# Latent attention loop, third quad: transposes, values products and the third key product in another order

## The diff under test

In quad t = 2, TensorE does the fourth group of transposes (number 4) ahead of the values products, and the third key product ahead of the latent values; ScalarE takes the two results in that order, and the semaphores waited for follow it.

```diff
@@ ScalarE, latent_pair @@
                         if t == 2:
-                            take_values(n + 1, 1 - par)
+                            take_key(n + 1, 1 - par, 2)
                     if now:
                         latent_exp(n, t, 2)
                     if ahead:
                         if t == 1:
                             take_key(n + 1, 1 - par, 0)
                         if t == 2:
-                            take_key(n + 1, 1 - par, 2)
+                            take_values(n + 1, 1 - par)
                     if now:
                         latent_exp(n, t, 3)
@@ TensorE, latent_pair @@
                     if t == 3 and ahead:
-                        keys(n + 1, 3, lk_ready, n * QUADS + QUADS + 3)
+                        keys(n + 1, 3, lv_ready, n + 2)
...
+                    if turned and t == 2:
+                        quad_turn(n, t, 4, k)
                     if t >= 2 and now:
                         quad_values(n, par, t - 2, k)
                     if t < 2 and before_:
                         quad_values(n - 1, 1 - par, t + 2, k and k - 1)
                     if turned:
-                        quad_turn(n, t, 4, k)
+                        if t != 2:
+                            quad_turn(n, t, 4, k)
                         quad_turn(n, t, 5, k)
...
                         if t == 2:
-                            latent_values(n + 1, n * QUADS + QUADS + 2)
-                            keys(n + 1, 2, lv_ready, n + 2)
+                            keys(n + 1, 2, lk_ready, n * QUADS + QUADS + 2)
+                            latent_values(n + 1, n * QUADS + QUADS + 3)
```

## The computation

```python
h = _L0_tok_ref(x, ...)                       # 64 x 37 x 256
h = jnp.concatenate([h, txt], axis=1)         # 64 x 165 x 256
h = h + _L0_attn_ref(_layernorm(h, axis=-1), ...)

def _L0_attn_ref(x, W_q, W_k, W_v, W_o, W_down_kv, W_up_k, W_up_v):
    q = x @ W_q; k = x @ W_k; v = x @ W_v
    latent_kv = (k + v) @ W_down_kv           # 64 wide
    k_rec = latent_kv @ W_up_k                # 16 heads of 16
    v_rec = latent_kv @ W_up_v
    scores = einsum('bhqd,bhkd->bhqk', qh, k_rec) / sqrt(d) * decay
    out = softmax(scores) @ v_rec
    return out @ W_o

h = h + _L0_ffn_ref(_layernorm(h, axis=-1), ...)
```

## Where the time went without the edit

| | before |
|---|---|
| median time | 3,878.36 us |
| profiled execution, its own time | 3,882.82 us |
| span of the profile | 3,881.0 us |
| TensorE matmul busy | 3,037.3 us (78%) |
| VectorE busy | 2,445.3 us (63%) |
| ScalarE busy | 1,606.8 us (41%) |
| GpSimd busy | 962.8 us (25%) |

### One profiled run, no edit

One profiled execution on the slowest core, in us unless ns is written; L12 is line 12 of the kernel. 1 busy time (PEld: TensorE's weight loads), 2 busy tenths in 40 slices (PEclk: granted clock), 3 DMA queues, 4 the chain that ended last, 5 costly groups with the idle time before them and its releaser, 6 DMA issues.

```text
span 3881.0 us, 61178 instructions
## 1 busy us (share of the span) xinstructions
PE 3037.3 (78%) x20957; PEld 2046.7 (53%) x20957; DVE 2445.3 (63%) x6063; ACT 1606.8 (41%) x5581; POOL 962.8 (25%) x1063
## 2 busy tenths in 40 slices
PE   3589999999999999778888888888888886488200
PEld 2445555555555555456556566656666665366100
DVE  3557777777777777646666666666666665666433
ACT  2256556665566665523233233332332332377100
POOL 0100000000000000022333333322333332466677
PEclk9878888888888888888888998998989988799655
DMA  6100010000000000133434444444444442365565
GB/s 172 44 15 22 22 31 24 22 22 22 27 28 22 23 22 23 29 107 113 117 118 130 130 130 130 128 128 124 126 128 116 126 124 84 113 183 183 164 165 163
DMA packets 241954, 349.18 MB, mean 90 GB/s; under 512 B 40155, under 2 KB 202519, under 8 KB 237423
## 3 DMA queue, kind: packets, MB, share of 16 engines
q1 hardware_dynamic: 199151, 263.87, 23.0%
q0 software_dynamic: 39360, 79.55, 7.3%
q10 hardware_dynamic: 3136, 1.84, 0.2%
HBM read 189.13 MB, written 155.96 MB: 89 GB/s over the span
## 4 chain that ended last, share of the span: by engine, by line
DMA 18%; PE 13%; POOL 8%; DVE 8%; issue 7%; SPq 2%; ACT 1%; DVEq 0%; POOLq 0%
DMA rel_span<-arena 6%; POOL arena L785 4%; DMA arena<-rel_span 4%; DMA expert_queries<-arena 3%; PE bank_p L1864 3%; DMA arena<-routed_rows,rowi 2%; PE bank_c L1864 2%; DMA arena<-expert_queries,qidx 2%; PE wide L1857 2%; POOL arena L747 2%; PE wide L1893 2%; DVE arena L1318 1%; SPq L597 1%; POOL rsA L754 1%; DVE arena L1419 1%
## 5 line engine op out<-in xcount | busy, mean ns | idle before, releaser
L861 ACT ACTIVATE arena<-arena 128x165 f32<-128x165 f32 x1536 | 645.7, 424 | 185.5 <-DVE arena L1224 185.3
L1218 DVE TENSOR_TENSOR arena<-wide,decay 128x990 f32<-128x990 f32 x256 | 302.5, 1182 | 227.4 <-PE wide L1711 225.8
L703 POOL COPY arena<-arena 128x192 f32<-128x192 f32 x128 | 40.9, 350 | 1321.6 <-DVE arena L1240 1321.6
L1857 PE MATMUL wide<-ow,arena 128*110 128x256 f32 x1536 | 356.3, 394 | 3.3 <-DVEq L1423 3.3
L1857 PEld LDWEIGHTS wide<-ow,arena 128*110 128x110 f32 x1536 | 277.1, 182 | 82.1 <-issue 12.4
L747 POOL DMA_INDIRECT arena<-expert_queries,qidx x192 | 203.5, 1060 | 402.2 <-DMA expert_queries<-arena 340.5
L1224 DVE TENSOR_REDUCE arena<-arena 128x6 f32<-128x990 f32 x256 | 300.0, 1172 | 0.1
L861 ACT ACTIVATION_READ_ACCUMULATOR arena<-arena 128x1 f32 x1536 | 291.1, 190 | 0.0
L1864 PE MATMUL bank_p<-qw,arena 128*110 128x512 f32 x384 | 226.4, 721 | 81.5 <-DVE arena L1318 81.5
L1711 PE MATMUL wide<-arena 32*128 32x165 f32 (+1 forms) x4096 | 230.4, 388 | 0.0
L757 POOL TENSOR_TENSOR rsB<-veB,neghalf 110x3 f32<-110x3 f32 x32 | 49.2, 1536 | 679.6 <-DVE veB L1472 679.6
(11 more groups left out here) (270 smaller groups left out, 6581.0 us busy)
## 6 DMA issues: line engine op xcount, KB each, us to landing
expert_queries<-arena SPq DMA_DIRECT2D x96, 440.0 KB
masks<-onehot_rows SPq DMA_DIRECT2D x32, 1320.0 KB, 6.7
rel_span<-arena SPq DMA_DIRECT2D x64, 493.5 KB, 9.1
expert_rows<-arena SPq DMA_DIRECT2D x180, 128.0 KB
arena<-h_rows SPq DMA_DIRECT2D x64, 330.0 KB
h_rows<-arena SPq DMA_DIRECT2D x32, 330.0 KB
arena<-rel_span SPq DMA_DIRECT2D x128, 82.5 KB
resid_rows<-resid SPq DMA_DIRECT2D x32, 330.0 KB
```

The costliest lines, as they stand in the source:

```text
L861: last = nc.scalar.activation(row, row, ACT.Exp, bias=lmax[:, place, 3 * (j % 2) + s:3 * (j % 2) + s + 1], scale=1.0, accum_out=sums[:, s, ...
L1218: nc.vector.tensor_tensor(lsc[:, place].rearrange("p s (h k) -> p h s k", h=2), both, same, ALU.mult).then_inc(ls_taken, 1)
L1857: i = mm(ACC[j // 2][0:TT, (j % 2) * D:(j % 2 + 1) * D], lhs(j), rhs, start=seq_start and j != 1, stop=last_, skip_group_check=True)
```

## Forecast, written ahead of the run

TensorE sets the latent loop's pace. Order gives under 8 us over 31 pairs; a clock that never fell, at most some 125 us, of which about 38 us was expected to stay: 3,840 us, range 3,760 to 3,900.

## On the chip

Run time went down by 3.6%.

The changed kernel took 3,734.23 us (median of four runs, 3,725.91 to 3,751.10), against 3,876.60 us for the kernel before, four runs too. The ratio is 0.9637, with a 95% interval of 0.9599 to 0.9674: 142 us less.

The account below looks back on a forecast made before the run.

Parts of the forecast that it names:

- the order by itself: Third quad of the latent loop: idle time about as long, at unchanged clock 0.2 us a pair or less, under 8 us.
- where the gain could come from: Latent loop behind the third quad's gaps: about 14 us of each pair at half rate, 7 if the clock stayed up.
- the clock would fall later instead: Last quad: VectorE leaves TensorE idle, the clock falls there; a quarter to a third stays, 1.2 us a pair, 38 us.
- the size of the full gain: Last quad without a fall: VectorE's work of about 10 us limits the gain to 4 us a pair, some 125 us.
- The rival that did not come: Clock falls at the same point, latent values at half rate before the next scores: about 3,905 us; slower given 0.28.

## Looking back

### Why the prediction was wrong

**The cause.** The kernel got 142 us faster because TensorE's granted clock stopped falling from 2.4 to 1.2 GHz (1.00 to 0.50) once in each image pair of the latent loop. Before, a pair took 44.4 us and the mean granted clock of the loop was 0.84; after, 39.7 us and 1.00. 4.7 us over 31 pairs is 146 us; the first pairs gain less, and the loop's own difference is 138.5 us. That it is the clock and not waits saved by the order is shown by a kernel with the old order and all its old semaphore waits, in which three matmuls that nobody reads filled the 0.74 us that TensorE waited, ahead of the third key product, for the copy of the latent values: every pair but the first two took 39.7 us, at a clock of 1.00, and the time was 0.9631 of before, where the change itself has 0.9637. Why the new order keeps the clock up, the runs do not show.

**Right: the order by itself is worth next to nothing.** I had put it at 0.2 us a pair or less at an unchanged clock, idle time being as long as before. The two waits of the third quad are 0.69 + 0.53 = 1.22 us after and 0.41 + 0.74 = 1.15 us before, and a pair without a fall takes 39.7 us in the new order, and in the old one too, where unread matmuls filled one of its waits or both.

**Right: where the gain could come from.** Before, about 14 us of each pair ran at half rate (13 us of them, 1,001 to 1,014, read 0.50), and I saw that the stretch behind the gaps was the only large sum.

**Wrong, and decisive: that the clock would fall later instead.** I reasoned that at full clock VectorE would leave TensorE idle in the last quad, that the clock would fall there, and that only a quarter to a third of the gain, 1.2 us a pair or 38 us, would stay. The premise holds: after the change, in a stretch of 6 us of the last quad TensorE was busy for 4.30, and a wait of 1.43 us and the end of one of 0.66 us stand in it. The conclusion does not: the granted clock of that stretch was 1.00. In one of the 29 pairs after from the third on the clock did fall, at 962 us, right behind the waits of the third quad, and that pair took 41.2 us. In none of the kernels run did a fall begin at the waits of 0.66 and 1.43 us. I had taken the length of idle time to be what makes the clock fall, and a counterexample stood in the trace before: in the first quad a wait of 0.87 us was not followed by a fall, while that of 0.74 us was.

```profile
980.75 0.52 PE L1728 MATMUL bank_h<-ident,arena 128*74 128x128 f32 x3 [0.87 <-DVE arena L1235]
```

The sum of the waits does no better: with the key product alone moved the third quad waits 0.42 + 0.53 us, less than the 1.22 us of the whole change, and the clock fell in 25 of 29 pairs. Just before the fall of the kernel before, TensorE did the last transposes (0.52 us) and the latent values (1.16 us), and then came the wait. Around the 1.43 us wait, which no fall followed, it made the output projections (1.89 and 1.09 us). Why the one wait is followed by a fall and the other is not, the runs do not tell.

The Trainium skill, in "TensorE: Matmul & The Clock Gate", section "A second HAM failure mode: psum-queue depth-cycling", tells of a kernel in which short idle times of TensorE between groups of matmuls, as it goes through PSUM banks, were frequent enough for the clock to go up and down between its two levels. This case's trace agrees: before the change it fell once in every pair, with no wait of TensorE in the loop longer than 0.9 us.

**A term too small: the size of the full gain.** I had at most 4 us a pair, since VectorE's work of the last quad would bound it. Measured, that quad went from 16.1 to 12.0 us, 4.1 us, and the end of the third quad gave 0.6 us more, where the key product now takes 0.82 us and not 1.47.

**The rival that did not come.** I had a slower kernel, 3,905 us, if the clock fell at the same point, with the latent values at half rate. It would have needed a fall in each pair. (Its own terms, 1.16 less 0.65 us a pair, give 16 us of the 27 it adds; the rest, phase losses, had no row behind it.) With the transposes alone moved the clock did still fall in most pairs, and with the key product alone moved too, yet both were faster than before (0.985 and 0.978): some pairs had no fall, and some a short one.

**What stays open.** Why a given pair falls, and so why the new order has one fall where the old one has a fall in each pair. With the gaps of 0.42 and 0.74 us left open and five unread matmuls put into the second quad, only about a third of the pairs fell, and a pair without a fall took 40.8 us; before, with the same gaps, the clock fell in each pair, and each took 44.4 us. Either the spacing of the pairs decides, a fall setting the spacing at which the next one follows, or the added matmuls do; neither was tried alone. Since the added matmuls spared most falls where no gap was filled, the filled 0.74 us wait shows that the clock can be kept up there, and not that this wait alone makes it fall.

### What to carry to other kernels

When the mean granted clock of a loop that TensorE paces is below 1, find the instruction at which it falls, and price the fall and not the gap: here a wait was 0.74 us long, and a pair whose clock fell behind it took 4.7 us more. A cheap test before any reordering is to fill the wait with matmuls that nobody reads; if the time falls although work was added, the clock was the cost. Whether it is that wait needs a second kernel with the same matmuls elsewhere: here that one gained too, 0.982 against 0.965. A half of such a change is no measure of the whole, since each half left falls in most pairs.

### What was not expected of the hardware

- Work added made the kernel faster: the five unread matmuls a pair in the gaps took it to 0.965, and the same five in a busy quad, where a pair without a fall grew from 39.7 to 40.8 us, still to 0.982.
- The falls can come at an even beat: 29 pair times in a row of 44.4 to 44.5 us before, with the clock at 0.50 for about 14 us in each.
- Falls come in lengths: in the kernel with only the key product moved, pairs of 40.9 and of 44.3 us stand beside pairs of 39.5 us.
- The longest wait was harmless: after the change TensorE waited 1.43 us in the last quad of a pair at a granted clock of 1.00, while 0.74 us in the third quad before, and 0.53 us with the key product alone moved, were followed by falls.
